# Attention over 39 fields and two dense nets on 8 cores: long operations of VectorE and ScalarE by banks, outputs moved on the sync queue

## The chip, the cores and the metric

The kernel runs on the 8 cores of one Trainium2 chip. Each core takes 256 of the 2048 samples and all weights; the cores exchange nothing. The time is device microseconds of the slowest core. TensorE (PE) multiplies, VectorE (DVE), ScalarE (ACT) and GpSimd (POOL) work element by element, and SyncE (SP) issues DMA transfers. The rows write the queue of issues of an engine as SPq and ACTq. Each engine works through its own instructions in order and waits on semaphores for the others.

## The reference, cut to what matters

```python
dense_part = dense_input[:, :, None] * dense_embed[None]                         # 13 fields
sparse_part = sparse_embed[jnp.arange(N_SPARSE)[None, :], sparse_input]          # 26 fields, gathered
all_input = jnp.concatenate([dense_part, sparse_part], axis=1).reshape(b, -1)    # b x 39*64
linear_out = all_input @ lin_w.T + lin_b
dnn_out = _dnn(all_input, ...) @ dnn_out_w.T + dnn_out_b                         # 2496 -> 1024 -> 512 -> 256 -> 1
att = all_input.reshape(b, -1, E)
for i in range(3):
    q = (att @ wq[i].T).reshape(b, f, 8, 8)
    v = (att @ wv[i].T).reshape(b, f, 8, 8)
    attn = softmax(einsum('bihd,bjhd->bhij', q, q) / 8 ** 0.5)
    att = relu(einsum('bhij,bjhd->bihd', attn, v).reshape(b, f, 64) + att @ wr[i].T)
att_out = _dnn(att.reshape(b, -1), ...) @ att_dnn_out_w.T + att_dnn_out_b        # the same sizes
return sigmoid(linear_out + dnn_out + att_out)
```

## The kernel before, in words

There are two stages. The attention stage keeps the 256 samples of a core as 11 chunks of up to 24, and goes through them once a layer: 33 **units** (unit u is chunk u mod 11 of layer u div 11). A unit has 16 parts (12 in the last chunk); three parts make a **bank**, one of four PSUM buffers `psS`. The 172 banks are the clock of the whole stage: a unit begins each 5.33 banks, 3 units take 16 banks, and every engine's program is a loop over banks `b`, in which functions such as `mixed_at(u)` say in which bank a step of unit u stands.

For each bank TensorE computes scores (line 544), VectorE takes the maximum of each row (line 650), GpSimd (in the first layer in turn with VectorE) spreads it to a diagonal `m_diag` (line 332), TensorE subtracts it by a matmul (the shift, line 553), ScalarE takes the exponential `e_sb` (line 705), and TensorE mixes the values with it into `psO` (line 580). TensorE does two banks a step: scores b, shift b-2, scores b+1, shift b-1, mixing, then a projection or values where one is due.

Around this ring, once a unit:

- q: projection on TensorE (line 287), copy to `qr` by ScalarE, `write_q` to DRAM on ScalarE's queue, and `read_q` on the sync queue, which brings it back in two layouts by seven DMAs (three `q_bd`, four `q_heads`). There are two buffers, so `read_q` of unit j waits (line 526) until all scores of unit j-2 are done.
- output: VectorE turns the mixed `psO` (`dve_turn_mixed`), takes reciprocals, GpSimd divides, VectorE turns the result back into `o_back` (`dve_turn_back`, line 371). ScalarE's queue writes it to DRAM (`write_o`, one DMA) and, when that has landed, reads it into `o_dense` (`read_o`, two DMAs). VectorE adds the residual part (`dve_add`, line 375), ScalarE takes the relu (line 380), which is the x of the next layer.
- x: `act_high` rounds x (line 312), `dve_low` takes the rest (line 318), for the projection in two parts.
- in the first layer also gathers by GpSimd, and `pair_chunk`: four DMAs on the sync queue copy x of a chunk for the dense stage. The sync queue also loads the first two tiles of weights (`load_w0`, 1280 KB each) behind the reads of slots 15 and 16.

`at(b, when)` finds the unit whose step stands in bank b. A step of two units, or two steps, can fall in one bank; then they follow each other on their engine. The dense stage prepares x in two parts, multiplies by the weights tile by tile, and takes in the last heads of the attention stage as `late_steps`.

Of the kernel before, what the change touches and what calls it, by code (L numbers as in the profile page):

```python
# [119 lines left out]
def attention_stage(nc, keep, sem, a, filled, ident, lin_w, w_ring, w0_in, x_pair, x_paired):  # L120
# [19 lines left out]
    E_RING, V_RING, Q_RING, O_RING, RING = 6, 3, 2, 3, 4  # L140
# [4 lines left out]
    o_dram = nc.dram_tensor("o_rows", (O_RING, P, HALVES, HF), F32, kind="Internal").ap()  # L145
# [10 lines left out]
    with ExitStack() as ctx:  # L156
# [67 lines left out]
        o_out = sem("o_out")  # L224
# [17 lines left out]
        def pair_chunk(sp, c):  # L242
            for half in range(2):
                copy_pair(sp, x_pair[half], x[c].rearrange("p g s f -> p (g s f)"), half, PACK * filled[c] // 2,
                          PACK * G4 * c, F, x_paired[c % 2])
# [23 lines left out]
        def read_o(act, ring):  # L269
            src = o_dram[ring].rearrange("(r s) hf x -> hf r s x", s=LANES)  # L270
            for hf in range(HALVES):
                act.dma_start(o_dense[E + 32 * hf:E + 32 * hf + 32], src[hf][:, 0:PACK, :]).then_inc(o_in, 16)
        O_OUT, O_IN = 16, 32
# [128 lines left out]
        steps = -(-start(slots) // (2 * HALF)) * 2  # L402
        first = lambda u: layer(u) == 0

        def added(u):

            return u - LAG if 0 <= u - LAG < units else None

        starting = lambda u: u + 2 < CHUNKS
        values_at = lambda u: (start(u) + 2 if starting(u) else start(u + 1) - 6) // HALF // 2 * 2
        turn_at = lambda u: (start(u) + 0) // HALF // 2 * 2
        project_at = lambda u: (start(u) + (10 if starting(u) else 0)) // HALF // 2 * 2
        split_at = lambda u: turn_at(u) + 1 if starting(u) else project_at(u) - (2 if u + 2 != CHUNKS else 1)
        add_at = lambda u: -(-start(u) // HALF) + 1
        mixed_at = lambda u: -(-(start(u + 1) + 2 * HALF) // (2 * HALF)) * 2 + 1
# [3 lines left out]
        def at(b, when):  # L423
            return next((u for u in range(first_slot, slots) if when(u) == b), None)
# [4 lines left out]
        for b in range(0, steps, 2):  # L429
# [3 lines left out]

# [4 lines left out]
        def vector_heads(dve, b, part):  # L438
# [8 lines left out]
            if part == 0 and u is not None and 0 <= u < units:  # L447
# [20 lines left out]
        def scalar_heads(act, b):  # L468
            u = at(b - 4, mixed_at)
            if u is not None and 0 <= u < units:  # L470

                act.wait_ge(turned_back, u + 1)
                if u >= O_RING:
                    act.wait_ge(res_added, u - O_RING + 1)
# [681 lines left out]
```

## Time and profile before

| | |
|---|---|
| median of three runs | 611.63 us (609.27 to 618.67) |
| profiled execution, its time | 611.74 us |
| its span, slowest core (core 1) | 609.5 us |
| spans of the eight cores | 585.4 to 609.5 us |
| mean granted clock of TensorE, core 1 | 0.961 |
| TensorE, VectorE, ScalarE, GpSimd busy, of the span | 82%, 63%, 58%, 42% |
| attention stage, core 1: first exponential, last | 46.2 us, 417.1 us |
| dense stage, core 1: from its first preparation of x | 424.0 us |

A busy share is a mean over stages. The stretch between the first and the last exponential is the one that the change rearranges. To read it, look first at how busy TensorE is in it, then at what its waits are put down to, then at the timeline around such a wait. A row of the timeline has start, length, engine, line, what is written from what, how many; brackets give the idle time ahead of it and who ended it. The profile numbers lines of the kernel before.

### The profile page before, as it was taken

The numbers are of one execution on the slowest core, as the hardware profiler recorded it, in microseconds if no ns is written. First come the engines' busy times: TensorE is split into PE (matmuls) and PEld (weight loads), VectorE is DVE, ScalarE is ACT, GpSimd is POOL, SyncE is SP. The second block draws the span as 40 slices with busy tenths as digits, with TensorE's granted clock in tenths as the row PEclk, the third lists the DMA queues.
The fourth block names the chain that finished last, engine by engine and source line by source line (L and its number), as shares of the span: only waits on it lengthen the run. The fifth ranks groups of instructions, "written<-read, shape, count | busy, mean of one in ns | idle before, by whom it ended". The sixth has DMA issues, their size and how long they took to land. (4 is left out here: it accounts for less than half of the span.)

```text
span 609.5 us, 16861 instructions; the slowest of 8 cores (585.4 to 609.5 us)
## 1 busy us (share of the span) xinstructions
PE 501.0 (82%) x6955; PEld 441.5 (72%) x6955; DVE 386.9 (63%) x536; ACT 356.1 (58%) x594; POOL 255.9 (42%) x254
## 2 busy tenths in 40 slices
PE   0268778778798899879988999993695998999997
PEld 0257666667677788668876888882695998799995
DVE  4425676576668677567876777764984877444440
ACT  2235455555668577667766878774853448544443
POOL 5746667568364566445664565663000000000000
PEclk9999989889899899999998999998799898999999
DMA  5426657556575644775655555541099498493000
GB/s 120 83 50 133 149 129 155 128 131 151 118 147 146 136 129 109 204 222 118 154 132 130 124 137 132 134 121 40 22 271 333 159 191 301 111 367 128 1 1 0
DMA packets 96702, 84.55 MB, mean 139 GB/s; under 512 B 61591, under 2 KB 87064, under 8 KB 94386
## 3 DMA queue, kind: packets, MB, share of 16 engines
q1 hardware_dynamic: 70754, 55.35, 36.9%
q10 hardware_dynamic: 23760, 26.37, 14.8%
q0 software_dynamic: 2112, 1.77, 2.0%
q8 instruction: 54, 0.88, 0.6%
q14 instruction: 22, 0.18, 0.1%
HBM read 55.82 MB, written 18.61 MB: 122 GB/s over the span
## 5 line engine op out<-in xcount | busy, mean ns | idle before, releaser
L332 POOL TENSOR_TENSOR m_diag<-m,minus_diag 117x468 fp32r<-117x468 f32 x151 | 154.1, 1027 | 140.8 <-DVE m L650 140.2
L544 PE MATMUL psS<-q_heads,q_bd 128*117 128x156 f32 x1032 | 178.6, 309 | 14.5 <-ACT e_sb L705 12.5
L544 PEld LDWEIGHTS psS<-q_heads,q_bd 128*117 128x117 f32 x1032 | 156.6, 187 | 28.6 <-ACT e_sb L705 18.5
L650 DVE TENSOR_REDUCE m<-psS 117x12 f32<-117x468 f32 x172 | 105.9, 623 | 67.9 <-PE psS L544 55.4
L968 PE MATMUL ps<-xT,w_part 128*128 128x256 f32 x960 | 126.4, 292 | 20.3 <-DVE w_part L895 17.5
L968 PEld LDWEIGHTS ps<-xT,w_part 128*128 128x128 f32 x960 | 121.2, 197 | 25.6 <-DVE w_part L895 18.3
L705 ACT ACTIVATE e_sb<-psS 117x468 f32<-117x468 f32 x172 | 91.4, 563 | 49.9 <-PE psS L553 17.4
L553 PE MATMUL psS<-m_diag,ones_block 117*117 117x468 f32 x172 | 84.2, 490 | 14.6 <-POOL m_diag L332 14.1
L891 ACT ACTIVATE w_part<-w_ring 128x1280 fp32r<-128x1280 f32 x32 | 40.6, 1270 | 66.9 <-PE ps L968 54.8
L895 DVE TENSOR_TENSOR w_part<-w_ring,w_part 128x1280 fp32r<-128x1280 f32 x32 | 47.7, 1490 | 49.7 <-ACT w_part L891 49.5
L238 POOL DMA_INDIRECT xt<-in_table,rows x66 | 69.9, 1060 | 20.0 <-issue 15.5
L580 PEld LDWEIGHTS psO<-e_sb,v_sb 117*32 117x32 f32 x4128 | 51.6, 111 | 34.3 <-issue 32.1
L353 ACT ACTIVATE v_sb<-psP,is_sample 117x512 f32<-117x512 f32 x99 | 60.9, 686 | 23.0 <-PE psP L293 22.5
L580 PE MATMUL psO<-e_sb,v_sb 117*32 117x39 f32 x4128 | 64.7, 207 | 10.0 <-issue 9.8
L318 DVE TENSOR_TENSOR x_part<-x,x_part 64x468 fp32r<-64x468 f32 x66 | 44.9, 680 | 25.3 <-issue 12.1
L375 DVE TENSOR_TENSOR o_dense<-o_dense,qr 64x936 f32<-64x936 f32 x33 | 45.2, 1369 | 23.6 <-DMA o_dense<-o_rows 23.1
L345 ACT ACTIVATE qr<-psP 128x468 f32<-128x468 f32 x66 | 33.7, 564 | 40.5 <-PE psP L287 23.1
L287 PE MATMUL psP<-x_part,wqr_part 128*128 128x468 f32 x132 | 40.4, 432 | 19.5 <-issue 13.9
L380 ACT ACTIVATE x<-o_dense 64x468 f32<-64x468 f32 x66 | 39.6, 600 | 16.4 <-DVE o_dense L375 16.0
L365 POOL TENSOR_TENSOR o_normed<-o_turned,recips 128x480 f32<-128x480 f32 x33 | 35.3, 1069 | 26.7 <-DVE recips L362 26.1
L553 PEld LDWEIGHTS psS<-m_diag,ones_block 117*117 117x117 f32 x172 | 31.6, 184 | 20.0 <-POOL m_diag L332 19.9
L293 PE MATMUL psP<-wv,x 128*117 128x128 f32 x264 | 39.9, 297 | 5.3 <-issue 2.9
(61 smaller groups left out, 395.8 us busy)
## 6 DMA issues: line engine op xcount, KB each, us to landing
q_heads<-q_rows SPq DMA_DIRECT2D x132, 78.0 KB
o_rows<-o_back ACTq DMA_DIRECT2D x33, 312.0 KB
w_ring<-in_dnn_w SPq DMA_DIRECT2D x8, 1280.0 KB, 14.7
w_ring<-in_att_w SPq DMA_DIRECT2D x8, 1280.0 KB, 12.6
q_rows<-qr ACTq DMA_DIRECT2D x66, 117.0 KB
q_bd<-q_rows SPq DMA_DIRECT2D x99, 78.0 KB
o_dense<-o_rows ACTq DMA_DIRECT2D x66, 117.0 KB
w_ring<-x SPq DMA_DIRECT2D x19, 117.0 KB
```

The lines of the kernel that those rows point to most:

```text
L238: nc.gpsimd.indirect_dma_start(out=xt[c % XT_RING][:, g, half, :], out_offset=None, in_=a["table"], in_offset=bass.IndirectOffsetOnAxis(ap ...
L318: last = nc.vector.tensor_tensor(x_part[own_rows(1 - half), half, :], x[u % X_RING][own_rows(half)].rearrange("p g s f -> p (g s f)"), x_p ...
L332: engine.tensor_tensor(m_diag[:, b % RING], m[:, b % RING, :].unsqueeze(2).to_broadcast([T, HEADS, F]), minus_diag[0:T, :].unsqueeze(1).to ...
L353: nc.scalar.activation(dst, src, ACT.Copy, scale=is_sample[0:T, k:k + 1]).then_inc(v_spread, 1)
L375: nc.vector.tensor_tensor(flat(mixed), o_dense[E:P].rearrange("p s x -> p (s x)"), flat(qr[u % QR_RING][E:P]), ALU.add).then_inc(res_added, 1)
L544: last = nc.tensor.matmul(psS[0:T, b % RING, j * HC:(j + 1) * HC], q_bd[u % Q_RING][:, hf, g].rearrange("p s f -> p (s f)"), q_heads[u % Q ...
L553: nc.tensor.matmul(psS[0:T, b % RING, 0:HALF * HC], ones_block[0:T, 0:T], m_diag[:, b % RING].rearrange("p h f -> p (h f)"), start=False, ...
L580: last = nc.tensor.matmul(psO[32 * q:32 * q + 32, hf, g * F:(g + 1) * F], v_sb[:, u % V_RING, g % G4 * 2 + g // G4, hf * QUADS + q, :], e_ ...
L650: nc.vector.tensor_reduce(m[:, b % RING, :], psS[0:T, b % RING, 0:HALF * HC].rearrange("p (h f) -> p h f", h=HEADS), AX_X, ALU.max).then_i ...
L705: nc.scalar.activation(e_sb[:, k % E_RING].rearrange("p h f -> p (h f)"), psS[0:T, k % RING, 0:HALF * HC], ACT.Exp, scale=SCALE) \
L895: nc.vector.tensor_tensor(w_part[:, i % 2, LO, 0:chunks(i)], raw_piece(i), w_part[:, i % 2, HI, 0:chunks(i)].bitcast(F32), ALU.subtract).t ...
L968: last = nc.tensor.matmul(ps[:, tile % 4, 0:B], w_part[0:k, i % 2, wp, c - j * KH, :], xT[0:k, xp, c, :], start=(c == 0 and m == 0), stop= ...
```

## The change

Three things are changed.

1. Where the steps stand. `high_at`, `low_at`, `spread_at`, `copy_at` and `project_at` are shifted; the turn back, the move, the addition and the relu get tables (`back_bank`, `move_bank`, `add_bank`, `relu_bank`), in which `first_free` passes over the banks in which VectorE or ScalarE already has a long operation. TensorE's values come behind projection and turn. TensorE signals the mixing once for all parts of a step.
2. The output goes from `o_back` to `o_dense` by `move_o`: six DMAs of 32 rows, SBUF to SBUF, with no DRAM tensor between. They are on the sync queue but for the last two units, which stay on ScalarE's. `dve_turn_back` of unit u waits for `o_in` of unit u-1 where it waited for `o_out`.
3. The sync queue's program is a loop over banks: in bank b first a move, then a read, then the pair copies, which are issued once for two chunks.

```diff
-        def write_o(act, ring):
-            act.dma_start(o_dram[ring], o_back[:, :, 0:HF]).then_inc(o_out, 16)
...
+        def move_o(eng, u):
+
+            eng.wait_ge(turned_back, u + 1)
+            if u:
+                eng.wait_ge(res_added, u)
+            for k in range(PACK):
+                for hf in range(HALVES):
+                    eng.dma_start(o_dense[E + 32 * hf:E + 32 * hf + 32, k, :], o_back[k:P:LANES, hf, 0:HF]) \
+                       .then_inc(o_in, 16)
+        O_IN = 16 * PACK * HALVES
...
+        spread_at = lambda u: values_at(u) + (2 if starting(u) else 1)
+        high_at = lambda u: turn_at(u) + (1 if starting(u) else -4)
+        low_at = lambda u: high_at(u) + 1
+        project_at = lambda u: turn_at(u) + (2 if starting(u) else 0)
+        copy_at = lambda u: project_at(u) + 1
+        read_at = lambda u: project_at(u) + 3
...
+        on_vector = {mixed_at(u) for u in range(units)} | {low_at(u) for u in range(-2, units - 2)}
+        on_scalar = {w(u) for w in (spread_at, high_at, copy_at) for u in range(-2, units - 2)}
+        back_bank = [first_free(mixed_at(u) + 3, on_vector) for u in range(units)]
+        move_bank, add_bank, relu_bank = [], [], []
+        for u in range(units):
+            move_bank.append(max(back_bank[u], add_bank[-1] if u else 0) + 1)
+            add_bank.append(first_free(move_bank[u] + 3, on_vector))
+            relu_bank.append(first_free(add_bank[u] + 1, on_scalar))
...
-            u = at(b - 3, mixed_at)
-            if part == 0 and u is not None and 0 <= u < units:
+            u = at(b, back_at, all_units)
+            if part == 0 and u is not None:
                 dve.wait_ge(normed, u + 1)
                 if u:
-                    dve.wait_ge(o_out, O_OUT * u)
+                    dve.wait_ge(o_in, O_IN * u)
                 dve_turn_back(dve)
...
-                for u in range(first_slot, units):
-                    j = u + 2
+                for b in range(read_at(first_slot), cut - 3):
+                    u = at(b, move_at, all_units)
+                    if u is not None and u < units - 2:
+                        move_o(sp, u)
+                    u = at(b, read_at)
+                    j = units if u is None else u + 2
                     if j < units:
...
-                    if j < CHUNKS:
+                    if j < CHUNKS and (j % 2 == 1 or j == CHUNKS - 1):
                         sp.wait_ge(x_taken, j + 1)
                         sp.wait_ge(x_dense, j + 1)
-                        pair_chunk(sp, j)
+                        pair_chunks(sp, j - j % 2, j)
```

What the tables say for five units of the last layer, in banks (unit: turn back, move, addition, relu): 24: 138, 141, 144, 146; 25: 142, 145, 150, 154; 26: 148, 151, 156, 158; 27: 154, 157, 160, 162; 28: 158, 161, 165, 166. The reads of units 28, 29, 30, 31 and 32 stand in banks 139, 143, 149, 155 and 159, and are freed by the scores ahead of banks 142, 147, 152, 158 and 163. Before, the turn back stood in the same banks, and the addition of units 24 to 28 in 143, 148, 153, 159 and 164.

On SyncE, around bank 140, the reads of units 28 and 29 (`q_bd0` and `q_heads0`, then `q_bd1` and `q_heads1`) followed each other:

```order
L258 DMA q_bd0<-q_rows 32x16x39 [waits s_done,q_out0]
L258 DMA q_bd0<-q_rows 32x16x39 x2
L262 DMA q_heads0<-q_rows 32x624 x4
L258 DMA q_bd1<-q_rows 32x16x39 [waits s_done,q_out1]
L258 DMA q_bd1<-q_rows 32x16x39 x2
L262 DMA q_heads1<-q_rows 32x624 x4
```

Now, from the same read of unit 28 on, moves stand between them:

```order
L257 DMA q_bd0<-q_rows 32x16x39 [waits s_done,q_out0]
L257 DMA q_bd0<-q_rows 32x16x39 x2
L261 DMA q_heads0<-q_rows 32x624 x4
L272 DMA o_dense<-o_back 32x312 [waits res_added,turned_back]
L272 DMA o_dense<-o_back 32x312 x5
L257 DMA q_bd1<-q_rows 32x16x39 [waits s_done,q_out1]
L257 DMA q_bd1<-q_rows 32x16x39 x2
L261 DMA q_heads1<-q_rows 32x624 x4
L272 DMA o_dense<-o_back 32x312 [waits res_added,turned_back]
L272 DMA o_dense<-o_back 32x312 x5
```

Behind each read stand the six DMAs of a move (of unit 24, then of unit 25), and the next read behind them.

On VectorE, from the maxima of banks 141 and 142 on, turn back and addition (of units 25 and 24) stood one maximum apart, and turned mix and low part (`x_part`) in one bank:

```order
L650 TENSOR_REDUCE m<-psS 117x12 [waits diag_pool,s_done] x2
L371 STREAM_TRANSPOSE o_back<-o_normed 128x640 [waits o_out,normed]
L650 TENSOR_REDUCE m<-psS 117x12 [waits diag_pool,s_done]
L375 TENSOR_TENSOR o_dense<-o_dense,qr 64x936 [waits x_relued,o_in]
L650 TENSOR_REDUCE m<-psS 117x12 [waits diag_pool,s_done] x2
L359 STREAM_TRANSPOSE o_turned<-psO 128x640 [waits normed,mix_done]
L318 TENSOR_TENSOR x_part<-x,x_part 64x468 [waits x_high]
L318 TENSOR_TENSOR x_part<-x,x_part 64x468
```

Now:

```order
L659 TENSOR_REDUCE m<-psS 117x12 [waits diag_pool,s_done] x2
L372 STREAM_TRANSPOSE o_back<-o_normed 128x640 [waits o_in,normed]
L659 TENSOR_REDUCE m<-psS 117x12 [waits diag_pool,s_done]
L319 TENSOR_TENSOR x_part<-x,x_part 64x468 [waits x_high]
L319 TENSOR_TENSOR x_part<-x,x_part 64x468
L659 TENSOR_REDUCE m<-psS 117x12 [waits diag_pool,s_done]
L376 TENSOR_TENSOR o_dense<-o_dense,qr 64x936 [waits x_relued,o_in]
L659 TENSOR_REDUCE m<-psS 117x12 [waits diag_pool,s_done]
L360 STREAM_TRANSPOSE o_turned<-psO 128x640 [waits normed,mix_done]
```

The turn back (line 372) waits for `o_in`, which the moves raise. The low part has left the bank of the turned mix, and a maximum stands between any two long operations.

On ScalarE, in bank 138 (the exponential there is that of bank 136), relu and high part stood together, and writes and reads of the output behind:

```order
L705 ACTIVATE e_sb<-psS 117x468 [waits mix_done,shifted]
L380 ACTIVATE x<-o_dense 64x468 [waits res_added]
L380 ACTIVATE x<-o_dense 64x468
L312 ACTIVATE x_part<-x 64x468 [waits x_relued,qr_done]
L312 ACTIVATE x_part<-x 64x468
L705 ACTIVATE e_sb<-psS 117x468 [waits mix_done,shifted]
L353 ACTIVATE v_sb<-psP,is_sample 117x64x8 [waits mix_done,v_done]
L353 ACTIVATE v_sb<-psP,is_sample 117x64x8 x2
```

Now:

```order
L714 ACTIVATE e_sb<-psS 117x468 [waits mix_done,shifted]
L381 ACTIVATE x<-o_dense 64x468 [waits res_added]
L381 ACTIVATE x<-o_dense 64x468
L714 ACTIVATE e_sb<-psS 117x468 [waits mix_done,shifted]
L354 ACTIVATE v_sb<-psP,is_sample 117x64x8 [waits mix_done,v_done]
L354 ACTIVATE v_sb<-psP,is_sample 117x64x8 x2
```

The high part (`x_part`) has gone to other banks, and the DMAs of the output have left the queue.

## Rows read from the trace of the kernel before

**Rows 1.** The table of stretches, core 1: busy us of each engine, clock, DMA.
```profile
50.00:160.00 110.00, 88.17 (x1422) 74.52 (x1421) 72.33 (x104) 62.26 (x115) 71.65 (x68) 0.95 0.62 135
...
275.00:418.00 143.00, 132.36 (x2499) 113.58 (x2501) 105.93 (x154) 105.03 (x191) 87.22 (x88) 0.99 0.53 128
```
**Rows 2.** TensorE's waits from 160 to 418 us: total us, times, longest.
```profile
PE psS L544 <- ACT e_sb L705: 11.3, 18, 1.4
PE psS L553 <- POOL m_diag L332: 10.7, 11, 2.7
```
**Rows 3.** TensorE's waits from 50 to 160 us.
```profile
PE psS L553 <- POOL m_diag L332: 3.4, 2, 2.3
...
PE psS L544 <- ACT e_sb L705: 1.3, 2, 0.8
```
**Rows 4.** Timeline: start us, us, engine and line, what; in brackets the idle before.
```profile
366.44 1.22 ACT L380 ACTIVATE x<-o_dense 64x468 f32<-64x468 f32 x2 [0.39 <-DVE o_dense L375]
...
367.68 1.20 ACT L312 ACTIVATE x_part<-x 64x468 fp32r<-64x468 f32 x2
...
369.51 1.07 PE L544 MATMUL psS<-q_heads,q_bd 128*117 128x156 f32 x6 [0.54 <-ACT e_sb L705]
```
**Rows 5.** Timeline, VectorE and TensorE, some us later.
```profile
374.04 0.83 DVE L371 STREAM_TRANSPOSE o_back<-o_normed 128x640 f32<-128x640 f32 x1
...
374.90 1.26 DVE L375 TENSOR_TENSOR o_dense<-o_dense,qr 64x936 f32<-64x936 f32 x1
...
377.82 0.47 PE L553 MATMUL psS<-m_diag,ones_block 117*117 117x468 f32 x1 [0.51 <-POOL m_diag L332]
```
**Rows 6.** Waits of SyncE's queue over the span.
```profile
SPq L526 <- PE psS L544: 137.8, 25, 12.1
```
**Rows 7.** Timeline around the turn back of unit 25.
```profile
358.54 1.05 PE L544 MATMUL psS<-q_heads,q_bd 128*117 128x156 f32 x6 [0.77 <-ACT e_sb L705]
...
359.67 1.91 SPq L258 DMA_DIRECT2D q_bd<-q_rows  x3
...
361.62 2.68 SPq L262 DMA_DIRECT2D q_heads<-q_rows  x4
...
363.00 0.83 DVE L371 STREAM_TRANSPOSE o_back<-o_normed 128x640 f32<-128x640 f32 x1
...
363.76 0.60 DVE L650 TENSOR_REDUCE m<-psS 117x12 f32<-117x468 f32 x1
...
364.44 0.97 POOL L332 TENSOR_TENSOR m_diag<-m,minus_diag 117x468 fp32r<-117x468 f32 x1 [0.31 <-DVE m L650]
...
366.01 0.48 PE L553 MATMUL psS<-m_diag,ones_block 117*117 117x468 f32 x1
```
**Rows 8.** Timeline around the read behind bank 146.
```profile
367.81 0.96 PE L544 MATMUL psS<-q_heads,q_bd 128*117 128x156 f32 x6
...
368.84 1.90 SPq L258 DMA_DIRECT2D q_bd<-q_rows  x3
...
370.79 1.99 SPq L262 DMA_DIRECT2D q_heads<-q_rows  x4
```
**Rows 9.** Timeline: two copies to o_dense and the addition that waits.
```profile
409.15 0.79 ACTq L272 DMA_DIRECT2D o_dense<-o_rows  x2
...
412.00 1.55 DVE L375 TENSOR_TENSOR o_dense<-o_dense,qr 64x936 f32<-64x936 f32 x1 [0.41 <-DMA o_dense<-o_rows]
```
**Rows 10.** Timeline around the first load of weights.
```profile
239.83 0.54 ACTq L272 DMA_DIRECT2D o_dense<-o_rows  x1
...
241.89 0.42 SPq L107 DMA_DIRECT2D w_ring<-in_dnn_w  x1
...
246.00 1.13 DVE L375 TENSOR_TENSOR o_dense<-o_dense,qr 64x936 f32<-64x936 f32 x1 [3.67 <-DMA o_dense<-o_rows]
```
**Rows 11.** Tile w_ring from 235 to 290 us: its two loads.
```profile
DMA to landing us min/median/max: 9.0/9.6/10.3
```
**Rows 12.** Timeline, start of the dense stage.
```profile
430.98 1.13 DVE L375 TENSOR_TENSOR o_dense<-o_dense,qr 64x936 f32<-64x936 f32 x1
```

More of the change, by code:

```diff
@@ L420, in attention_stage, with at @@
+        assert all(add_at(u) < copy_at(u + QR_RING - 2) for u in range(units - QR_RING))
         first_slot = -2
         first_step = turn_at(first_slot)
-        def at(b, when):
-            return next((u for u in range(first_slot, slots) if when(u) == b), None)
+        def at(b, when, own=range(first_slot, slots)):
+            return next((u for u in own if when(u) == b), None)
+        all_units = range(units)
         edges = [start(u) for u in range(units + 1)]
         mixed_before = {b: 0 for b in range(first_step, 1, 2)}
-        for b in range(0, steps, 2):
+        for b in range(0, -(-start(slots) // (2 * HALF)) * 2, 2):
@@ L445, in vector_heads @@
                 dve_recip(dve)
-            u = at(b - 3, mixed_at)
-            if part == 0 and u is not None and 0 <= u < units:
+            u = at(b, back_at, all_units)
+            if part == 0 and u is not None:
                 dve.wait_ge(normed, u + 1)
                 if u:
-                    dve.wait_ge(o_out, O_OUT * u)
+                    dve.wait_ge(o_in, O_IN * u)
                 dve_turn_back(dve)
-            u = at(b, add_at)
-            k = None if u is None else added(u)
+            k = at(b, add_at, all_units)
             if part == 1 and k is not None:
@@ L460, in pool_heads @@
         def pool_heads(pool, b):
-            u = at(b - 1, mixed_at)
-            if u is not None and 0 <= u < units:
+            u = at(b - 1, mixed_at, all_units)
+            if u is not None:
                 pool.wait_ge(recip_done, u + 1)
@@ L468, in scalar_heads @@
         def scalar_heads(act, b):
[L469 to L474, printed above, removed]
[L475 to L484 removed]
+            u = at(b, move_at, all_units)
+            if u is not None and u >= units - 2:
+                move_o(act, u)
+            k = at(b, relu_at, all_units)
             if k is not None:
@@ L583, in _ @@
                                 e_sb[:, k // HALF % E_RING, k % HALF * QUADS + q, :], start=True, stop=True)
-                        last.then_inc(mix_done, 1)
-                    u = at(b, values_at)
-                    if u is not None and 0 <= u + 1 < units:
-                        pe.wait_ge(qr_copied, 2 * min(u + (2 if starting(u) else 3), units))
-                        pe_values(pe, u + 1, layer(u + 1))
+                    if due:
+                        last.then_inc(mix_done, len(due))
                     u = at(b, project_at)
@@ L609, in _ @@
                         pe_turn(pe, c)
+                    u = at(b, values_at)
+                    if u is not None and 0 <= u + 1 < units:
+                        pe.wait_ge(qr_copied, 2 * min(u + (2 if starting(u) else 3), units))
+                        pe_values(pe, u + 1, layer(u + 1))
             @block.vector
```

58 lines of the change are left out of this document (23 added, 35 removed).

## The prediction

> **What bounds the kernel now.** I read the stretches first. In the attention stage (50 to 418 us, most of the 609.5 us span) TensorE is busy for 88.17 of 110 us in the first layer and for 132.36 of 143 us late in the stage [rows 1]: it is nearly the bound, so a saving there can only come out of its gaps. The waits of TensorE name them: for the exponentials of ScalarE 11.3 us and for the diagonals of GpSimd 10.7 us behind 160 us [rows 2], and 1.3 and 3.4 us of the same two before it [rows 3]. Together 26.7 us.
>
> The timeline tells what makes them. On ScalarE the two relu operations (1.22 us) and the two copies of `act_high` (1.20 us) stand in one bank; the exponential behind them is late, and TensorE stands 0.54 us [rows 4]. On VectorE the turn back (0.83 us) and the addition (1.26 us) follow each other, the maxima come late, then the diagonal, and TensorE stands 0.51 us [rows 5]. Every bank runs through the same ring: scores (PE), maximum (DVE), diagonal (POOL), shift (PE). A delay of VectorE longer than the ring's slack stands on TensorE in full.
>
> **The change, part by part.** *Long operations apart.* Turn back, addition, low part and turned mix get banks of their own, and so do relu, high part, spread and copy. This removes the pattern of [rows 4] and [rows 5]. Of the 26.7 us I take 24 as gone, since some waits come from the stretch of the weight loads. Against it, in one unit of three `act_high` now stands in the bank of the projection that it must wait for, which I price at 0 to 0.5 us and hide under what follows.
>
> *ScalarE's queue.* Three issues a unit leave it (about 0.5 and twice 0.4 us, as the pair of 0.79 us in [rows 9]). None of TensorE's waits names them, so nothing for them beyond the 24.
>
> *The outputs on the sync queue.* This decides. SyncE works in order. Each read of q (`read_q`) waits until all scores of the unit whose buffer it overwrites are done; behind 160 us that is what SyncE does with most of its time, and over the span it waits 137.8 us so, 25 times [rows 6]. The order of the new kernel (see the change) puts the move of unit u behind such a read. Call W the bank whose start frees the read. The chain after the last scores before W is then: seven issues of the read, six of the move, landing. The read's issues last 3.94 us (368.84 to 372.78 [rows 8]), once 4.63 us (359.67 to 364.30 [rows 7]). A move's issue isn't in this trace; the nearest is the copy of three times as many pieces, 0.79 us for two, so six take 2.4 us. Landing: issued until 409.94, used at 412.00, 2.1 us [rows 9]. The sum is 8.4 us, at most 9.1; I take L = 8.5 us.
>
> Who waits for it: `dve_turn_back(u)` overwrites `o_back` and so waits for the landing of move u-1, where it used to wait for a single write that ScalarE's queue had issued at once. Behind it on VectorE stand the maxima, and behind them diagonal and shift. With D = bank of the turn back of unit u less W of the read ahead of move u-1, the table of the new kernel has D = 0 for units 8, 12, 15, 18, 22, 25, 28, D = 1 for 5, 10, 13, 16, 19, 23, 26, 29, and D = 2 or 3 for most others.
> - D = 0, read off unit 25: scores of bank 141 end at 359.59, the read starts at 359.67, the turn back ran at 363.00, the shift of bank 143 at 366.01 [rows 7]. From the start of a turn back to the end of that diagonal it took 2.41 us (363.00 to 365.41), with the handover 2.5. New: 359.6 + 8.5 + 2.5 = 370.6, which is 4.6 us after 366.01.
> - D = 1, unit 26: scores of bank 146 end at 368.77 [rows 8], the shift of bank 149 ran at 377.82 [rows 5]. New: 368.8 + 8.5 + 2.5 = 379.8, 2.0 us later; since 0.54 and 0.51 us of waits before it are already counted as removed, 3.0.
> - D = 2: one more step of two banks (364.18 to 367.81 would be 3.6 us); the slack is 10 us and more, L + 2.5 = 11.0. Nothing to 1 us; 0.
>
> Six of D = 0 without a load: 27.6 us. Eight of D = 1: 24. The price falls on TensorE itself and starts anew for every unit, since each wait is counted from scores that TensorE has just done.
>
> *The weight loads.* Two loads of 1280 KB stand on the sync queue behind the reads of slots 15 and 16, with moves 13 and 14 right behind them. They landed 9.0 to 10.3 us after their issue [rows 11]. On one queue a move lands after the load: 3.94 + 0.42 + 9.6 + 0.3 = 14.3 us after the scores. For unit 14 (D = 2, slack 10.2) that costs 14.3 + 2.5 - 10.2 = 6.6, for unit 15 (D = 0, slack 6.4) 10.4: 17 us. In the trace the copies to `o_dense`, issued by ScalarE until 240.37 just ahead of the load, were used at 246.00, 5.6 us later [rows 10]; if a move shared like that, the two would cost 13. The Trainium skill ("DMA: Bandwidth & Descriptors", "Queues, rings and completion order") says that the DMA engines take turns between the queue of SyncE and that of ScalarE but consume one queue in its order; by it the 17 holds, and the trace, where a copy on the other queue overtook a load, agrees.
>
> *Pair copies of two chunks*: half as many issues, the same bytes; two of them stand ahead of moves 5 and 6 in the first layer. 2 us. *Dense stage*: one addition (1.13 us, on the chain that ended last [rows 12]) leaves the stretch in which VectorE and ScalarE prepare x: 1 us less.
>
> The sum, against the profiled execution's 611.74 us (the median of the runs is 611.63, so the same): + 27.6 + 24 + 17 + 2 - 24 - 1 = + 45.6, so **657 us**.
>
> **The rivals.**
> *It does what its first half promises.* If the turn back never waited, the 24 + 1 us would be gone, and what is left is the addition, three banks behind its move. That gives 611.7 - 25 + about 10 for additions that wait (seven units with the move's bank right behind W, some 1.4 us each) = 597 us. For it: the moves stand one bank or more behind their turn back, and no bytes go through DRAM. Against it: the wait of [rows 6], and a move of unit 24 that stands one bank ahead of the turn back of unit 25.
> *The queue is quicker than its rows.* With L = 6.5 (moves, each a third of the pieces, at 0.2 us, landing 0.8 us sooner) D = 0 costs 2.6, D = 1 costs 1.0 and the loads 13: 15.6 + 8 + 13 + 2 - 25 = + 14, so 625 us; from L below 5.6 on it isn't slower at all.
> *The clock.* Where TensorE was busy 80% of the time its granted clock was 0.95, at 93% it was 0.99 [rows 1]. The new gaps bring the late layers nearer to the first; 4% of the 132 us of work in the later row, and of some 100 us before it, is 9 us. With L = 9.1 on top (14 units by 0.6) 675 us.
> *More cover than I see*: if a later unit's wait were hidden in the gap of the one before, half of the 52 us would go: 631 us. Against it: the banks lie five apart, and the gap of one is over before the next read is freed.
>
> **How the numbers follow.** The forecast's case, 637 to 677 us (L from 7.9 to 9.1, loads 13 or 17, clock or not, and some 8 us of slack that I read too small): 0.76. Half the cost or a quicker queue, 612 to 637: 0.10. As promised, 592 to 608: 0.10. Beyond 677: 0.04. The range takes most of the second case: 622 to 682. About 2% (12 us) is what a measurement of this kernel can tell from no change. Faster than 599.4: 0.07. Within: 0.12. Slower than 623.9: 0.81.
>
> **What would show it.** In the new trace VectorE waits for DMA `o_dense<-o_back` ahead of `o_back` (line 372), 4 to 5 us in D = 0 units and 3 to 4 in D = 1, over 60 us in sum, with a repeat of 16 banks; TensorE waits for `m_diag` 50 us and more instead of 14.1; the waits for `e_sb` fall below 5. The longest wait stands at units 14 and 15, beside the loads. SyncE's issues run read, move, read, move without a pause between a read and its move. I am wrong if the moves start before the read of the same unit has its scores, if their issue is far below 0.4 us, or if the wait stands on VectorE without TensorE standing.

## The result, and the profile after

The changed kernel takes 710.34 us (median of five runs, 707.84 to 723.07), the kernel before 612.14 us in the same series: ratio 1.160, 95% interval 1.155 to 1.165. That is 98 us slower. Forecast were 657 us and 622 to 682, so the side was right and the size half of what came. The profiled execution took 712.22 us; its slowest core is core 4, span 709.9 us, mean granted clock 0.887. In some executions of every kernel the cores of one die run at a lower granted clock than those of the other: the medians are of all runs, the ratios leave such runs out, and for `e2`, `e4` and `e9` below I read a core of the undisturbed die.

I read the stretches first, as before. The first layer, and the same length of 143 us late in the attention stage, answer to [rows 1]:

```profile
50.00:160.00 110.00, 87.56 (x1407) 75.55 (x1395) 69.88 (x100) 60.97 (x112) 69.38 (x67) 0.91 0.54 116
375.00:518.00 143.00, 103.33 (x1628) 87.29 (x1630) 73.43 (x102) 71.35 (x130) 67.11 (x60) 0.83 0.26 63
```

TensorE was busy 132.36 of 143 us there and is busy 103.33 us now, and at a clock of 0.83 where it was 0.99. The waits, of VectorE and TensorE over the span, answer to [rows 2, 3]:

```profile
DVE o_back L372 <- DMA o_dense<-o_back: 103.8, 20, 11.6
...
PE psS L561 <- POOL m_diag L333: 85.3, 22, 10.7
...
PE psS L552 <- ACT e_sb L714: 16.5, 33, 0.9
```

The wait for `m_diag` has grown from 14.1 to 85.3 us. That for `e_sb` (11.3 + 1.3 us before) has not gone: 16.5 us. The waits of SyncE's queue answer to [rows 6]; the second line, a move that waits for the addition of the unit before, is new:

```profile
SPq L534 <- PE psS L552: 147.7, 22, 13.8
...
SPq L269 <- DVE o_dense L376: 29.0, 12, 5.4
```

The timeline around the turn back of unit 25 answers to [rows 7]:

```profile
428.69 1.05 PE L552 MATMUL psS<-q_heads,q_bd 128*117 128x156 f32 x6 [0.28 <-ACT e_sb L714]
...
429.81 3.00 SPq L257 DMA_DIRECT2D q_bd<-q_rows  x3
...
432.86 2.02 SPq L261 DMA_DIRECT2D q_heads<-q_rows  x4
...
434.97 3.71 SPq L272 DMA_DIRECT2D o_dense<-o_back  x6
...
440.11 0.84 DVE L372 STREAM_TRANSPOSE o_back<-o_normed 128x640 f32<-128x640 f32 x1 [7.01 <-DMA o_dense<-o_back]
...
443.04 0.74 PE L561 MATMUL psS<-m_diag,ones_block 117*117 117x468 f32 x1 [6.01 <-POOL m_diag L333]
...
444.39 2.06 PE L294 MATMUL psP<-wv,x 128*117 128x128 f32 x8
```

Read it downwards. The scores end at 429.74, the read follows at once (seven issues until 434.88), the move behind it (six issues until 438.68), and 1.43 us later VectorE may turn back. Diagonal and shift follow, and TensorE has stood for 6.01 us. Look then at how long the shift takes: 0.74 us, where it took 0.48 before the pause. The stretches from that shift on show why:

```profile
443.04:447.50 4.46, 4.46 (x46) 3.97 (x47) 3.36 (x5) 1.58 (x3) 2.73 (x2) 0.50 0.01 4
447.60:452.00 4.40, 4.40 (x87) 3.93 (x87) 1.89 (x4) 3.85 (x8) 2.89 (x3) 1.00 0.44 70
```

For 4.46 us behind the pause the granted clock was 0.50, the level of 1.2 GHz, and TensorE did 46 matmuls; in the next 4.40 us it was 1.00, the level of 2.4 GHz, and it did 87 (the shapes differ in part, so the shift is the fairer comparison). The same stands behind thirteen of the waits for `m_diag` (3.6 to 10.7 us long, before 216.98, 244.79, 262.65, 295.39 and so on to 508.23): stretches of some 4.2 us at 0.50 to 0.60. The Trainium skill ("TensorE: Matmul & The Clock Gate", "HAM oscillation — how this bites in real kernels") tells of a loop in which each wait for a DMA puts the work behind it on the low clock, anew in every round. This trace agrees, with 0.50 in the row above; the wait here is for a diagonal that a copy holds up.

The busy times of the two profiles, before and then after, give the share of the clock:

```profile
PE 501.0 (82%) x6955; PEld 441.5 (72%) x6955; DVE 386.9 (63%) x536; ACT 356.1 (58%) x594; POOL 255.9 (42%) x254
```

```profile
PE 533.9 (75%) x6955; PEld 467.0 (66%) x6955; DVE 395.8 (56%) x536; ACT 358.2 (50%) x594; POOL 276.5 (39%) x254
```

So the 100.4 us between the two spans (709.9 less 609.5) divide so: TensorE's busy time went from 501.0 to 533.9 us for the same 6955 matmuls, + 32.9; its idle time from 108.5 to 176.0 us, + 67.5.

### The profile page after: what moved, and what is told of

Its sections match the earlier page's. It is cut to its first block and busy times, and to the rows that moved or that the text cites. A ratio compares the mean times of both kernels' runs of the same rounds, so it can differ in the third digit from the quotient of the medians.

```text
span 709.9 us, 16905 instructions; the slowest of 8 cores (692.1 to 709.9 us)
## 1 busy us (share of the span) xinstructions
PE 533.9 (75%) x6955; PEld 467.0 (66%) x6955; DVE 395.8 (56%) x536; ACT 358.2 (50%) x594; POOL 276.5 (39%) x254
## 3 DMA queue, kind: packets, MB, share of 16 engines
q1 hardware_dynamic: 78082, 62.79, 34.3%
## 5 line engine op out<-in xcount | busy, mean ns | idle before, releaser
L333 POOL TENSOR_TENSOR m_diag<-m,minus_diag 117x468 fp32r<-117x468 f32 x151 | 165.2, 1099 | 223.3 <-DVE m L659 195.2
L552 PE MATMUL psS<-q_heads,q_bd 128*117 128x156 f32 x1032 | 192.5, 327 | 20.2 <-ACT e_sb L714 16.5
L552 PEld LDWEIGHTS psS<-q_heads,q_bd 128*117 128x117 f32 x1032 | 169.0, 202 | 37.2 <-ACT e_sb L714 27.1
L714 ACT ACTIVATE e_sb<-psS 117x468 f32<-117x468 f32 x172 | 94.9, 564 | 128.8 <-PE psS L561 104.5
L561 PE MATMUL psS<-m_diag,ones_block 117*117 117x468 f32 x172 | 90.5, 526 | 87.6 <-POOL m_diag L333 85.3
L977 PE MATMUL ps<-xT,w_part 128*128 128x256 f32 x960 | 126.2, 292 | 18.5 <-DVE w_part L904 16.5
L372 DVE STREAM_TRANSPOSE o_back<-o_normed 128x640 f32<-128x640 f32 x33 | 27.8, 843 | 104.1 <-DMA o_dense<-o_back 103.8
L319 DVE TENSOR_TENSOR x_part<-x,x_part 64x468 fp32r<-64x468 f32 x66 | 51.3, 777 | 30.0 <-ACT x_part L313 28.7
L366 POOL TENSOR_TENSOR o_normed<-o_turned,recips 128x480 f32<-128x480 f32 x33 | 45.4, 1375 | 24.5 <-DVE recips L363 23.5
L313 ACT ACTIVATE x_part<-x 64x468 fp32r<-64x468 f32 x66 | 39.0, 591 | 26.6 <-PE psP L288 25.3
L294 PE MATMUL psP<-wv,x 128*117 128x128 f32 x264 | 51.2, 355 | 0.0
L288 PE MATMUL psP<-x_part,wqr_part 128*128 128x468 f32 x132 | 40.9, 437 | 11.6 <-DVE x_part L319 6.7
```

The source lines that it names most:

```text
L294: last = nc.tensor.matmul(psP[0:T, A, g * P:(g + 1) * P], x[u % X_RING][:, g].rearrange("p s f -> p (s f)"), wv[:, layer, :], start=True, ...
L319: last = nc.vector.tensor_tensor(x_part[own_rows(1 - half), half, :], x[u % X_RING][own_rows(half)].rearrange("p g s f -> p (g s f)"), x_p ...
L333: engine.tensor_tensor(m_diag[:, b % RING], m[:, b % RING, :].unsqueeze(2).to_broadcast([T, HEADS, F]), minus_diag[0:T, :].unsqueeze(1).to ...
L552: last = nc.tensor.matmul(psS[0:T, b % RING, j * HC:(j + 1) * HC], q_bd[u % Q_RING][:, hf, g].rearrange("p s f -> p (s f)"), q_heads[u % Q ...
L561: nc.tensor.matmul(psS[0:T, b % RING, 0:HALF * HC], ones_block[0:T, 0:T], m_diag[:, b % RING].rearrange("p h f -> p (h f)"), start=False, ...
L714: nc.scalar.activation(e_sb[:, k % E_RING].rearrange("p h f -> p (h f)"), psS[0:T, k % RING, 0:HALF * HC], ACT.Exp, scale=SCALE) \
```

## The experiments

Three theories were to be told apart. Theory 1: the turn back's wait for a move that is queued behind a blocked read is the loss, and the low clock follows from the pauses. Theory 2: the new copies by their form or by contention, or a clock that is low for another reason. Theory 3, formed later: why the re-placement gained nothing. The table has for each kernel the median, the ratio to the kernel before as it ran beside it, with its interval, and, over the span of one core of the profiled run, TensorE's waits for `m_diag` and for `e_sb` and its busy time, all in us.

| kernel | time | ratio (interval) | m_diag | e_sb | PE busy |
|---|---|---|---|---|---|
| before | 612.14 | | 14.1 | 12.5 | 501.0 |
| after | 710.34 | 1.160 (1.155 to 1.165) | 85.3 | 16.5 | 533.9 |
| e1 two buffers of o_back | 628.69 | 1.024 (1.016 to 1.032) | 24.7 | 18.3 | 501.1 |
| e2 reads behind moves | 651.20 | 1.057 (1.047 to 1.067) | 22.6 | 17.0 | 507.1 |
| e3 moves on ScalarE's queue | 688.24 | 1.124 (1.118 to 1.130) | 4.7 | 63.6 | 526.5 |
| e4 placement alone | 611.06 | 0.998 (0.993 to 1.002) | 3.3 | 27.6 | 493.4 |
| e5 = e1 + e2 | 639.54 | 1.053 (1.044 to 1.062) | 7.1 | 17.9 | 510.9 |
| e6 = e4, high part apart | 630.00 | 1.034 (1.026 to 1.043) | 27.5 | 9.9 | 503.1 |
| e7 loads behind moves | 707.72 | 1.163 (1.152 to 1.173) | 72.3 | 17.2 | 529.8 |
| e8 moves alone | 659.70 | 1.084 (1.075 to 1.093) | 53.0 | 9.9 | 516.9 |
| e9 = e6, additions later | 611.27 | 1.000 (0.996 to 1.004) | 14.9 | 11.4 | 493.9 |
| e10 additions as before | 660.43 | 1.085 (1.073 to 1.096) | 43.6 | 16.8 | 516.8 |
| e11 pauses without a queue | 711.27 | 1.163 (1.145 to 1.182) | 73.1 | 22.4 | 531.5 |
| e12 = e1 + e10 | 652.35 | 1.067 (1.059 to 1.075) | 34.3 | 17.2 | 513.9 |

**e1: o_back in two buffers.**

```diff
-    E_RING, V_RING, Q_RING, RING = 6, 3, 2, 4
+    E_RING, V_RING, Q_RING, RING = 5, 3, 2, 4
...
-    o_back = keep("o_back", [P, HALVES, HB])
+    o_back = keep("o_back", [P, 2, HALVES, HB])
...
-                if u:
-                    dve.wait_ge(o_in, O_IN * u)
+                if u >= 2:
+                    dve.wait_ge(o_in, O_IN * (u - 1))
```

> The changed kernel with o_back in two buffers, so that the turn back of unit u waits for the move of unit u-2, which has long landed; to make room e_sb has five buffers for six. Queues, banks and copies stay. Theory 1 (the turn back's wait for a move queued behind a blocked read is the loss, and the low clock follows from it): VectorE's wait of 103.8 us ahead of o_back goes to nearly nothing, but the addition of a unit now meets the same late move two or three banks behind the freeing bank; the move lands 9.8 to 10.9 us after the scores, that of one step of two banks more is hidden, so 2 to 3 us on each of some fifteen units: 625 to 650 us, clock back above 0.93. Theory 2 (the wait is only where a general slowing shows, by contention of the new copies or the low clock): another wait takes its place and the time stays above 690 us.

628.69 us: 82 of the 98 us are gone with one wait, by the same copies on the same queue. Theory 2 is out. TensorE's busy time is 501.1 us again. What the fifth buffer of `e_sb` for six costs is not shown apart; TensorE's wait for it is 18.3 us where it was 16.5. As foretold the addition meets the late move now:

```profile
DVE o_dense L376 <- DMA o_dense<-o_back: 34.1, 13, 8.6
```

**e2: each read in the bank that frees it.**

```diff
+        freed_at = lambda u: max(read_at(u), -(-start(u + 2 - Q_RING + 1) // HALF) if u + 2 >= Q_RING else -99)
...
-                    u = at(b, read_at)
+                    u = at(b, freed_at)
```

> The changed kernel with only the order on the sync queue changed: a read stands in the bank whose scores free it, so that most moves are issued ahead of the read that they stood behind. Same copies, same bytes, same queue, same banks on all other engines. Theory 1 (order behind a blocked read): the move lands some 5.2 us (3.7 issue, 1.4 landing) after its turn back, banks ahead of the next turn back; the waits for o_dense<-o_back go, 590 to 610 us, clock 0.95 to 0.96. Theory 2 (form of the copies, or contention, slows the kernel): the move's issues and landing are no shorter, and the time stays above 680 us. Between: the reads now come up to 3.7 us later than their scores allow, and if q is short of time TensorE waits for q_heads<-q_rows; then 620 to 650 us.

651.20 us: better by 59 us, and yet 40 us short of what theory 1 said; it is next to the case between, and TensorE does wait for reads as that case said. What I had not seen is that SyncE now stands for the addition instead of the scores, with the reads behind it:

```profile
SPq L269 <- DVE o_dense L376: 91.8, 27, 7.2
...
PE psS L553 <- DMA q_heads<-q_rows: 19.1, 10, 4.1
```

Nor had I seen that the move of unit 24, issued behind an addition, is late for the turn back one bank on:

```profile
369.81 1.57 DVE L376 TENSOR_TENSOR o_dense<-o_dense,qr 64x936 f32<-64x936 f32 x1
...
371.46 4.42 SPq L272 DMA_DIRECT2D o_dense<-o_back  x6
...
375.98 2.04 SPq L257 DMA_DIRECT2D q_bd<-q_rows  x3
...
377.59 0.85 DVE L372 STREAM_TRANSPOSE o_back<-o_normed 128x640 f32<-128x640 f32 x1 [3.68 <-DMA o_dense<-o_back]
```

Issue and landing are 6.1 us (371.46 to 377.59), and the table leaves them one bank. On one queue either kind of copy blocks the other; order only chooses which.

**e3: all moves on ScalarE's queue**, in the same banks (`if u is not None: move_o(act, u)` in `scalar_heads`, none on the sync queue).

> The changed kernel with all 33 moves on ScalarE's queue, in the same banks; the sync queue keeps reads, pair copies and loads in their order. Theory 1: no wait for blocked reads and none behind the weight loads, so VectorE's wait ahead of o_back is near nothing; but each move now holds ScalarE for its six issues (3.7 us), in which no exponential starts. TensorE's waits for e_sb grow from 16.5 us by 1 to 2 us a unit: 630 to 660 us. Rival (issues are free for ScalarE): 590 to 605 us. Theory 2 (contention of the copies): above 680 us.

688.24 us, above what theory 1 and its rival said and in the band of theory 2. The trace doesn't bear theory 2 out, and e1 excludes it for the sync queue: the wait for `m_diag` is 4.7 us, so the blocked read is gone, and TensorE's wait for `e_sb` is 63.6 us, 47 more, as six issues hold ScalarE itself. The kind of cost was foretold; its size, 1 to 2 us a unit, was not, nor the turn back's waits for moves that ScalarE gets to late, nor a busy time of 526.5 us, the low clock again:

```profile
DVE o_back L372 <- DMA o_dense<-o_back: 53.5, 16, 7.2
```

```profile
282.85 4.31 ACTq L272 DMA_DIRECT2D o_dense<-o_back  x6
...
287.27 1.02 ACT L346 ACTIVATE qr<-psP 128x468 f32<-128x468 f32 x2 [5.65 <-issue]
...
289.89 0.56 ACT L711 ACTIVATE e_sb<-psS 117x468 f32<-117x468 f32 x1 [1.60 <-issue]
...
290.50 1.06 PE L549 MATMUL psS<-q_heads,q_bd 128*117 128x156 f32 x6 [3.70 <-ACT e_sb L711]
```

The six issues end at 287.16, the copy of q and its two issues follow, and only then the exponential; TensorE has stood for 3.70 us.

**e4: the placement alone**, output by `write_o` and `read_o` on ScalarE's queue as before. TensorE's new order and the pair copies of two chunks stay in:

```diff
-            move_bank.append(max(back_bank[u], add_bank[-1] if u else 0) + 1)
-            add_bank.append(first_free(move_bank[u] + 3, on_vector))
+            move_bank.append(max(back_bank[u] + 2, add_bank[-1] if u else 0) + 1)
+            add_bank.append(first_free(move_bank[u] + 2, on_vector))
```

> The long operations in the new banks, but the output by the old way: one write to DRAM a bank behind the turn back, two reads back two banks later, all on ScalarE's queue, and an addition two banks behind them. The sync queue has reads, pair copies of two chunks and loads alone. Theory 1 with my prediction's price of the re-placement (24 us of TensorE's waits gone): 585 to 600 us. Rival (the re-placement is worth little, as in the changed kernel the waits for e_sb are 16.5 us, no less than the 12.6 before): 605 to 615 us.

611.06 us: the rival. The 24 us that I had booked as a gain are nothing. VectorE's half works: the wait for `m_diag` is 3.3 us where it was 14.1. ScalarE's half undoes it, 27.6 us for 12.5. The timeline of core 2 shows the pattern:

```profile
316.10 1.02 ACT L346 ACTIVATE qr<-psP 128x468 f32<-128x468 f32 x2 [0.37 <-PE psP L288]
...
317.15 0.79 ACTq L250 DMA_DIRECT2D q_rows<-qr  x2
...
318.04 0.56 ACT L722 ACTIVATE e_sb<-psS 117x468 f32<-117x468 f32 x1 [0.92 <-ACT qr L346]
...
318.50 1.18 ACT L313 ACTIVATE x_part<-x 64x468 fp32r<-64x468 f32 x2
...
319.71 0.56 ACT L722 ACTIVATE e_sb<-psS 117x468 f32<-117x468 f32 x1
...
320.29 1.22 ACT L381 ACTIVATE x<-o_dense 64x468 f32<-64x468 f32 x2
...
320.32 1.08 PE L560 MATMUL psS<-q_heads,q_bd 128*117 128x156 f32 x6 [0.39 <-ACT e_sb L722]
```

Copy and two issues, one exponential, high part, one exponential, relu: each has a bank to itself and none has slack ahead of it. Scores stand 0.39 us here. Over this core the waits behind a high part come to some 12 us, those behind the copy of q to some 7 us. In the kernel before, by its tables, relu and high part share a bank 13 times; the waits behind them are some 4.3 us where the copy of q stands in the bank ahead (seven times) and 1.6 us where that bank is empty (six times). Of eight high parts alone one cost anything, 0.4 us, though six of them have the relu (1.22 us) in the bank ahead. Now it is the copy with its two issues, or the spread (1.84 us). So an empty bank ahead isn't needed; that it is the length of what stands there is a reading that no run tests apart.

**e5: e1 and e2 together.**

> Both of the edits tried singly: o_back in two buffers (628.7 us alone) and each read in the bank that frees it (651.2 us alone). Theory 1 (the waits are a move that lands late: behind a blocked read, and one bank behind the addition that frees o_dense): with two buffers the turn back never waits, with the other order the move lands about 5 us after its issue began and the addition three banks behind it does not wait either; TensorE's wait for m_diag falls below 10 us and 608 to 618 us follows, as much as with the old way of the output (611.1 us), since the re-placement is worth nothing. Rival: the reads, now up to 3.7 us later, stop TensorE for q_heads (15.8 us in the second edit alone) and eat a part of it: 620 to 632 us.

639.54 us, worse than e1 alone and beyond both. Of the wait for `m_diag` 1.9 us are left behind 50 us of the span (5.1 stand ahead of it), and in its place stands

```profile
PE psS L553 <- DMA q_heads<-q_rows: 28.8, 13, 5.1
```

SyncE waited 90.9 us for additions, with the reads behind. My account of e2 had taken the order for the cause; the queue is short by order in either way.

**e6 and e9: the high part three banks ahead of its projection** (two where units lie four banks apart), on e4; e6 with additions one bank behind their reads, e9 with two except where the table has no bank.

```diff
-        high_at = lambda u: turn_at(u) + (1 if starting(u) else -4)
+        high_at = lambda u: turn_at(u) + (1 if starting(u) else -3 if turn_at(u) - turn_at(u - 1) > 4 else -2)
```

> The output by the old way, long operations placed, and one table changed: the high part stands three banks (two where the units lie four apart) ahead of its unit's projection, where it stood four ahead, right behind the exponential that follows the copy of q and its two writes, or in the bank of the projection before, for which it waits. The addition comes one bank earlier. Theory 3 (the re-placement gained 11 us on VectorE and lost 12 on ScalarE, because the high part follows the copy with only one exponential between): of the 11.9 us that TensorE waited behind the high part some 10 go, 598 to 604 us. Rival (any operation of 1.2 us between two exponentials of one step stops TensorE, wherever it stands): the waits for e_sb stay at 20 us and more, 608 to 614 us.

> As e6_high_apart, but the addition again two banks behind its reads, as in e4_placed_only, except in one unit a layer where the table leaves no bank. e6 took the waits for e_sb from 24.8 to 9.9 us, as theory 3 says, and lost more by additions one bank behind their reads (VectorE waited 56.5 us for o_dense<-o_rows). Theory 3: both waits are small now, m_diag below 8 us and e_sb near 10: 596 to 604 us. Rival (the low part, now beside other operations of VectorE, brings the m_diag waits back): 608 to 614 us.

630.00 us, beyond both of its cases, and 611.27 us, the rival. The wait for `e_sb` fell to 9.9 and 11.4 us, which is theory 3. But e6 lost more by additions that are too near to their reads,

```profile
DVE o_dense L376 <- DMA o_dense<-o_rows: 56.5, 25, 5.1
```

and in e9 VectorE waits 25.6 us so and 13.8 us for relus, and `m_diag` is back at 14.9 us. Its ratio is 1.000 (0.996 to 1.004): theory 3 explains the waits of ScalarE, the gain that I expected from it isn't there. In none of the three tables tried (e4, e6, e9) do the banks of a unit hold all long operations apart without one being late.

**e7: loads of weights right behind moves 13 and 14.**

```diff
-                    if u in (15, 16):
-                        load_w0(sp, a, w_ring, w0_in, u - 15)
+                        if u in (13, 14):
+                            load_w0(sp, a, w_ring, w0_in, u - 13)
```

(the second pair of lines directly behind `move_o(sp, u)`).

> The changed kernel with the two loads of weights right behind moves 13 and 14 on the sync queue, not ahead of them. The prediction priced the loads at 17 us; the trace of the changed kernel shows one wait of TensorE of 10.7 us at unit 15 and none at unit 14. Theory 1 corrected: the wait at unit 15 falls to some 5 us or less, and with it some 2 us of slowed work: 701 to 706 us (0.99 of the changed kernel). By the prediction's price 693 us. If loads share the engines with moves wherever they stand, 710 us as before.

707.72 us. Its interval holds the ratio of the changed kernel, so it can't tell 710 from the 701 to 706 that I expected; it does exclude the 693 us by the prediction's price of 17 us (a ratio of 1.13). In the trace TensorE's wait at unit 15 fell from 10.71 to 5.42 us, and its longest, now elsewhere, is 6.3 us.

**e8 and e10: which part of the placement costs 50 us more with moves.** e8 has moves, queue and TensorE's order as changed and high part, low part, turn back, addition and relu in their old banks; e10 is the changed kernel with the additions alone in their old banks (moves and relus follow them by the rules of their tables):

```diff
-            add_bank.append(first_free(move_bank[u] + 3, on_vector))
+            add_bank.append(-(-start(u + LAG) // HALF) + 1)
```

> The other half alone: moves, sync queue by banks and pair copies of two chunks as in the changed kernel, but high part, low part, turn back, addition and relu in the banks of the kernel before. Theory 1 (the loss is the sync queue's, the re-placement is worth nothing either way): 700 to 720 us, TensorE's wait for m_diag 75 to 100 us. Rival (the two halves spoil each other: the new banks bring the turn back closer to the move): below 680 us.

> The changed kernel with one table changed: the addition stands in the bank that it had in the kernel before, one to three banks earlier, and with it, by the rule of the table of moves (behind the addition of the unit before), most moves. High part, low part, turn back, relu rule, queue and copies stay. Theory 4 (the two halves meet here: later additions push each move from ahead of a read that blocks to behind it): two of three moves are issued ahead of the blocked read again, as in e8_moved_only, VectorE waits for o_dense<-o_back some 35 to 50 us instead of 103.8, and the time is 655 to 670 us. Rival (it is the new banks of the high and low parts that cost with moves): 695 to 710 us.

659.70 and 660.43 us: for e8 my rival, for e10 theory 4, and the two agree within their intervals. So the halves are not a sum: moves alone + 48 us, placement alone nothing, both + 98. The link is the table of moves. A move stands a bank behind the addition of the unit before; `first_free` puts additions later (those of units 24 to 28 by 1, 2, 3, 1 and 1 banks); and 23 of the 31 moves then stand behind a read whose scores are still to come, against 9 in e8 and in e10. VectorE's wait ahead of `o_back` is 36.4 us in e10, where it was 103.8. The timeline of e10 shows the one in three that is left, here with the move of unit 23 behind that of unit 22:

```profile
354.94 1.93 SPq L257 DMA_DIRECT2D q_bd<-q_rows  x3
...
356.92 3.13 SPq L261 DMA_DIRECT2D q_heads<-q_rows  x4
...
360.15 12.03 SPq L272 DMA_DIRECT2D o_dense<-o_back  x12
...
366.44 0.85 DVE L372 STREAM_TRANSPOSE o_back<-o_normed 128x640 f32<-128x640 f32 x1 [6.36 <-DMA o_dense<-o_back]
...
370.56 0.74 PE L561 MATMUL psS<-m_diag,ones_block 117*117 117x468 f32 x1 [6.63 <-POOL m_diag L333]
```

**e11: pauses without a queue.** On e4, the turn back of 15 units is done eight times:

```diff
+            for _ in range(times - 1):
+                nc.vector.transpose(o_back[:], o_normed[:]).then_inc(turned_again, 1)
+                again[0] += 1
+                dve.wait_ge(turned_again, again[0])
```

> e4_placed_only (611 us, output by the old way, nothing on the sync queue but reads, pairs and loads) with the turn back of the 15 units 5, 8, 10, 12, 13, 15, 16, 18, 19, 22, 23, 25, 26, 28, 29 done eight times over on the same data: some 6 us of VectorE more in each, the length of the waits in the changed kernel, with no queue in it. TensorE waits some 3.5 to 4.5 us for m_diag 15 times, 50 to 68 us. If pauses alone bring the low clock, TensorE's busy time rises from 500 us by 20 to 33 us as in the changed kernel (533.9), and the time is 685 to 710 us. If the low clock there came from the copies or from elsewhere, the busy time stays within 5 us of 500: 660 to 680 us.

711.27 us, the time of the changed kernel with none of its copies. TensorE's waits for `m_diag` are 73.1 us and its busy time rose from 493.4 us in e4 to 531.5. Behind a pause of 5.58 us:

```profile
186.11 6.13 DVE L376 STREAM_TRANSPOSE o_back<-o_normed 128x640 f32<-128x640 f32 x7
...
195.69 0.74 PE L576 MATMUL psS<-m_diag,ones_block 117*117 117x468 f32 x1 [5.58 <-POOL m_diag L333]
```

```profile
195.69:200.00 4.31, 4.31 (x44) 3.57 (x44) 1.07 (x2) 1.92 (x4) 1.81 (x2) 0.52 0.34 94
```

The clock is 0.52 for 4.31 us here too. Pauses of TensorE bring it, whatever makes them.

**e12: e1 and e10 together.**

> The changed kernel with both edits that helped: o_back in two buffers (628.7 us alone) and the additions in the banks of the kernel before (660.4 us alone). By the account so far two of three moves are then issued ahead of a read that blocks, and the turn back never waits; left are the additions of one unit in three, whose move still stands behind the read while the addition comes as early as before: one wait of some 5 us in 16 banks, 7 in all. 615 to 628 us, with TensorE's wait for m_diag 20 to 30 us. It would beat both kernels only below 605 us, if the earlier moves leave the additions no wait at all. Rival (the earlier additions wait more than the later ones did, 34.1 us with two buffers): 632 to 645 us.

652.35 us, above both bounds of the two cases that I had. With two buffers the late additions of the changed kernel are the better ones, as they give the move time:

```profile
DVE o_dense L376 <- DMA o_dense<-o_back: 33.4, 9, 5.3
```

Nine waits of 3.7 us in the mean, against thirteen of 2.6 in e1, for the same sum. TensorE waits 34.3 us for `m_diag` in 11 waits against 24.7 in 13, and its busy time is 513.9 us against 501.1: fewer and longer waits cost more, by the clock too. No version tried beats the kernel before: e4 and e9 equal it.

## Why the prediction was wrong, step by step

**Right: the mechanism and its places.** VectorE waits for `o_dense<-o_back` ahead of `o_back`, in every unit of D = 0 and D = 1, with a repeat of 16 banks, from unit 12 on SyncE issues the read and the move behind it without a pause in these units, and the longest wait stands at unit 15 beside a load. TensorE stands 85.3 us to VectorE's 103.8. e1 takes that one wait away and with it 82 us. Of the signs one was missed: the waits for `e_sb` were to fall below 5 us and are 16.5.

**The chain L: mis-sized by its parts.** Forecast 3.94 us for the read, 2.4 for the move, 2.1 for landing, 8.5 in all. Measured at unit 25: 5.1, 3.7 and 1.43, 10.4 us; over the blocked units from unit 12 on, but for the one behind the load, 9.5 to 10.9, once 11.6. Six issues took 0.62 us each, and the pair of 0.79 us in [rows 9], from which I had 0.4, was the wrong row. The issue doesn't follow the bytes (0.43 us for the load of 1280 KB, 0.62 for 39 KB); what in the form of the copy sets it, no run shows.

**The waits by class.** TensorE's single waits for the diagonal, added up by class: six D = 0 units without load 27.0 us (27.6 forecast, which is luck: 4.6 was priced for each, unit 8 has 0.3 and the others 4.3 to 6.1), eight D = 1 units 35.9 (24), the loads 10.7 (17: unit 15 by 10.71 against 10.4, unit 14 nothing against 6.6), and three of the D = 2 units, priced at nothing, 7.2. The sum is 80.9 us where I had 68.6. So the gross price of the queue was short by 12 us, most of it D = 1. At the load the prediction says that a copy on the other queue overtook it; that copy was issued 1.5 us ahead of the load [rows 10], so the row shows no overtaking. What the changed kernel shows is that on one queue the move is used only 5.9 us behind its last issue there, where elsewhere it is 1.43.

**The step that failed first: "of the 26.7 us I take 24 as gone".** e4 measures the gain of the placement as nothing, with 30.9 us of the same waits (3.3 + 27.6) against 26.7. I had read that the operations of a pair follow each other, and not what stands one bank ahead of each when they are taken apart: the high part now comes behind the copy of q or the spread. e6 and e9 move it away and the wait for `e_sb` falls to 9.9 and 11.4 us, but the waits of VectorE come back.

**The step that failed second: the clock, which the forecast left out** and a rival priced at 9 us from the mean clocks of two stretches [rows 1]. It costs 32.9 us. A mean over a stretch can't give it: each of thirteen pauses leaves some 4.2 us at 0.50 to 0.60, about 2 us of loss apiece and 27 us in all; behind the pauses of 2.76 and 3.04 us (clock 0.66 and 0.64) stand some 3 us more. Where the last 3 us are is open. e11 shows such a cost by pauses alone: 30.5 us over the kernel before, 38.1 over e4.

Together: 45.6 forecast, + 12 for the waits, + 24 for the gain that isn't there, + 33 for the clock, is some 115, and the spans differ by 100.4. The difference is about the 14.1 us of diagonal waits that stood before and have been swallowed by the new ones. That is a reading of the sums; no run shows it.

**What I didn't see at all** is that the placement and the queue meet. I took the moves' banks from the table as given and priced the additions' banks only for the additions. e8 and e10 show that the later additions make half of the loss, and the tables say how: they push moves behind reads. This doesn't change the sum above, as D was read off the new tables; it changes which part of the change is to blame.

**The rivals.** "As promised" (597) needed turn backs that never wait, and even e1 didn't come to it. "Quicker queue" had the sign of L wrong. "The clock" was the right one, priced at 9 us where 32.9 came. "More cover" is out: in thirteen of the fourteen units with D = 0 or 1 and no load TensorE stands 2.3 to 6.4 us.

## What to carry to other kernels

A queue that is worked off in order is a resource like an engine: ahead of each transfer ask what the one in front of it waits for, and when a table moves an operation, follow which transfers are keyed to it. Price a wait on a nearly bound TensorE twice, by its length and by the work behind it at half clock. Before taking long operations apart, look at what each will then stand behind: moved one behind the other, they are late one by one.

## What the runs showed of the hardware

- The issue of one copy of 32 rows of 1248 bytes, SBUF to SBUF, takes 0.62 us of the sync queue in most units (3.71 us for six, at times up to 5.00), more than a load of 1280 KB (0.43 us), and no less on ScalarE's queue (4.31 us for six in e3). VectorE goes on 1.42 to 1.44 us behind the last issue in eleven units, 1.60 in unit 26, and 1.7 to 4.0 in units 8 to 10 of the first layer.
- Waits of a queue are waits of the engine that issues. The Trainium skill ("DMA: Bandwidth & Descriptors", "Anatomy of one DMA — SWDGE (gpsimd) path") says that a semaphore wait happens on the issuing sequencer, while DMA engines just work off their queues. The traces agree: SyncE waited 147.7 us for scores in the changed kernel and 91.8 us for additions in e2, and the copies behind them did not start.
- Two stretches of the changed kernel behind shorter waits:

```profile
204.06:208.30 4.24, 4.24 (x76) 3.72 (x76) 2.74 (x4) 1.58 (x3) 3.78 (x3) 0.64 0.52 112
...
383.22:387.00 3.78, 3.78 (x66) 3.28 (x66) 3.39 (x5) 1.58 (x3) 3.52 (x3) 1.00 0.68 129
```

  Behind a wait of 1.37 us (at 383.22) the clock of the changed kernel stayed at 1.00, behind one of 3.04 us (at 204.06) it was 0.64 in the mean of 4.24 us, behind one of 6.01 us 0.50.
